# Expert stage: routing weights spread by DMA from DRAM instead of by selection products, and the elementwise work dealt out anew

**Profile.** The page is one execution under the profiler, slowest core; times in us unless marked ns, Lnnn a source line. Parts: engine busy times, 40 slices in busy tenths (PEclk is TensorE's granted clock), DMA queues, the critical chain, the costliest instruction groups (busy, mean ns, idle before and its releaser), DMA issues. The chain is left out here.

```text
span 579.6 us, 8898 instructions
## 1 busy us (share of the span) xinstructions
PE 509.3 (88%) x3044; PEld 401.7 (69%) x3044; DVE 394.0 (68%) x1045; ACT 308.2 (53%) x510; POOL 167.8 (29%) x182
## 2 busy tenths in 40 slices
PE   4697999999986899789999999997858999999984
PEld 4365666766654678568778788686747888888873
DVE  6878788888794766886886866676555545556521
ACT  2685677777774356457556554532323445564440
POOL 5212222222212274364554556523110110101000
PEclk9999999999998799999999999996867999999998
DMA  3532122221300000000000000000000000000020
GB/s 101 155 105 80 49 78 74 85 84 52 126 1 20 0 2 0 1 0 2 1 1 1 1 1 2 0 1 1 1 0 1 1 1 0 0 2 1 1 64 9
DMA packets 14045, 15.98 MB, mean 28 GB/s; under 512 B 2442, under 2 KB 12212, under 8 KB 14004
## 3 DMA queue, kind: packets, MB, share of 16 engines
q1 hardware_dynamic: 13620, 15.14, 8.3%
q10 hardware_dynamic: 384, 0.33, 0.2%
HBM read 8.10 MB, written 1.06 MB: 16 GB/s over the span
## 5 line engine op out<-in xcount | busy, mean ns | idle before, releaser
L928 POOL TENSOR_TENSOR aw_lo<-aw,aw_hi 128x512 fp32r<-128x512 f32 x68 | 88.5, 1309 | 69.5 <-ACT aw_hi L1096 69.3
L497 DVE TENSOR_REDUCE a_mx<-a_ring 128x2 f32<-128x512 f32 x128 | 85.3, 684 | 24.1 <-PE a_ring L706 23.5
L588 ACT ACTIVATE a_pt<-a_st 128x512 f32<-128x512 f32 x128 | 74.1, 596 | 31.9 <-PE a_st L732 30.3
L1011 DVE TENSOR_TENSOR su<-sg,t_c 128x512 f32<-128x512 f32 x68 | 46.5, 684 | 35.3 <-PE t_c L1164 21.1
L706 PE MATMUL a_ring<-a_kblk,a_qs 96*128 96x512 f32 x128 | 63.8, 505 | 5.4 <-DMA a_kblk<-a_qk_lo 2.3
L1091 ACT ACTIVATE sg<-t_b 128x512 f32<-128x512 f32 x68 | 40.4, 594 | 51.6 <-PE t_b L1164 51.4
L732 PE MATMUL a_st<-a_qs,a_kblk 128*128 128x256 f32 x256 | 55.4, 301 | 4.7 <-ACT a_qs L580 2.4
L732 PEld LDWEIGHTS a_st<-a_qs,a_kblk 128*128 128x128 f32 x256 | 47.2, 196 | 17.0 <-ACT a_pt L588 7.6
L1096 ACT ACTIVATE aw_hi<-aw 128x512 fp32r<-128x512 f32 x68 | 42.4, 627 | 25.9 <-DVE aw L1020 25.2
L1020 DVE TENSOR_TENSOR aw<-su,t_a 128x512 f32<-128x512 f32 x64 | 44.0, 688 | 8.2 <-POOL aw_lo L928 1.5
L706 PEld LDWEIGHTS a_ring<-a_kblk,a_qs 96*128 96x128 f32 x128 | 25.9, 204 | 26.3 <-DVE a_mx L497 15.2
(11 more groups left out here) (296 smaller groups left out, 1171.4 us busy)
## 6 DMA issues: line engine op xcount, KB each, us to landing
a_qs<-a_qk_hi SPq DMA_DIRECT2D x16, 128.0 KB
a_kblk<-a_qk_hi SPq DMA_DIRECT2D x60, 32.0 KB
a_raw<-in_gu_dram SPq DMA_DIRECT2D x2, 576.0 KB, 3.7
a_qs<-a_qk_lo SPq DMA_DIRECT2D x8, 128.0 KB
a_wmod<-in_gu_dram SPq DMA_DIRECT2D x2, 512.0 KB, 3.5
a_kblk<-a_qk_lo SPq DMA_DIRECT2D x30, 32.0 KB
out_dram<-x SPq DMA_DIRECT2D x1, 896.0 KB, 4.6
x<-in_L_attn_q_dram SPq DMA_DIRECT2D x1, 768.0 KB, 4.4
```

Of the source, the lines that this page charges most:

```text
L497: nc.vector.tensor_reduce(mx[:, qt, g, 2 * ip:2 * ip + 2], ring[k % 2][:, :, :], AX.X, ALU.max).then_inc(s["max"], 1)
L588: nc.scalar.activation(pt[:, g % 2, nt, 2 * ip:2 * ip + 2, :], st[k % 2][:, :, :], ACT.Exp, scale=ATTN_SCALE).then_inc(s["pt"], 1)
L928: nc.gpsimd.tensor_tensor(aw_lo[:, n % HL, :], aw[:, n % AW, :], aw_hi[:, n % HL, :].bitcast(F32), ALU.subtract).then_inc(s["aw_lo"], 1)
L1011: nc.vector.tensor_tensor(su[:, n % SU, :], sg[:, n % 2, :], u_ps[n % 2][:, :], ALU.mult).then_inc(s["su"], 1)
```

**Old kernel.**

- median of 3 runs (lowest to highest): 581.76 us (581.09 to 583.95)
- the profiled execution's own time: 581.36 us
- its span in the profile: 579.6 us
- TensorE matmul busy: 509.3 us, 88%
- VectorE busy: 394.0 us, 68%
- ScalarE busy: 308.2 us, 53%
- GpSimd busy: 167.8 us, 29%
- mean granted TensorE clock: 0.95
- first to last down product of the expert stage: 207.3 to 374.3 us

**Task.**

```python
scores = sigmoid(flat @ gate_w.T)                    # tokens x 32
masked = scores * expert_mask                        # best 4 of 8 groups of experts
topk_w, topk_i = top_k(masked, 8)
topk_w = topk_w / clip(topk_w.sum(-1, keepdims=True), 1e-12)
combine = zeros((T, E)).at[arange(T)[:, None], topk_i].add(topk_w)
for e in range(E):                                   # every expert, for all tokens
    h = silu(flat @ wg[e].T) * (flat @ wu[e].T)
    out = out + combine[:, e:e+1] * (h @ wd[e].T)
out = out + silu(flat @ shared_gate_w.T) * (flat @ shared_up_w.T) @ shared_down_w.T
```

**Patch.** The routing weights of a step, transposed to 32 rows of 512 tokens, go to a DRAM tensor `ct_rows` by one DMA; for each pair two DMAs of 64 partitions each read one row spread over the partitions into `wbc`, a ring of four buffers. The selection products, the selection matrix and the split of the weights into high and low parts are gone. The weighing moves from VectorE to GpSimd; low parts of even turns and of the first twelve are formed by VectorE, the others by GpSimd. `AHEAD` goes from 4 to 6, the down products' lag from 3 to 4 turns, and some places of the routing, of the gate and of the output shift by a turn or two. The shared expert's product is written to `aw` directly, with no copy. The outputs of the first three steps are transposed into a bank that the selection products held. (Lines of the same form, and semaphore names, are left out.)

```diff
-            T["su"] = sb("su", [P, 5, N2])
+            T["su"] = sb("su", [P, 7, N2])
...
-    AHEAD = 4
-    SU, AW, HL = AHEAD + 1, 3, 4
+    AHEAD, LAG = 6, 4
+    SU, AW, HL, WB = AHEAD + 1, 3, 4, 4
...
-    c2 = tmp("c2", [P, NT, 2, E])
-    ct2 = tmp("ct2", [P, 2, N2], F32R)
-    sel = tmp("sel", [P, EP, P], F32R)
+    ct = tmp("ct", [E, 2, N2])
+    wbc = tmp("wbc", [P, WB, N2])
+    ct_rows = nc.dram_tensor("ct_rows", (STEPS, E, N2), F32, kind="Internal").ap()
...
-    w_ps = [banks["a"][:, i, :] for i in range(2)]
...
+    out_ps = [banks["a"][:, 0, :]] * (STEPS - 1) + [banks["o"][:, :]]
...
-        return max(min(i - 3, weighed(i - 2)), -1)
+        return max(min(i - LAG, weighed(i - LAG + 1)), -1)
...
-    def spot(q, p):
-
-        return p - 2 if q == 0 and p < 16 else p
...
+    def routed(n):
+
+        q, p = divmod(n, NP)
+        return EP * q + min(p + 1, EP)
+
+    def on_vector(n):
+
+        return n % 2 == 0 or n < 2 * AHEAD
+
+    def low_done(eng, n):
+
+        if n < 0:
+            return
+        own_lows = [m for m in range(n + 1) if on_vector(m) == on_vector(n)]
+        eng.wait_ge(s["lo_dve" if on_vector(n) else "lo_pool"], len(own_lows))
+
+    def low(eng, v, n):
+
+        eng.wait_ge(s["aw_hi"], n + 1)
+        need(eng, s["down"], n - HL + 1)
+        v.tensor_tensor(aw_lo[:, n % HL, :], aw[:, n % AW, :], aw_hi[:, n % HL, :].bitcast(F32),
+                        ALU.subtract).then_inc(s["lo_dve" if on_vector(n) else "lo_pool"], 1)
...
+            for q in range(STEPS):
+                sp.wait_ge(s["ct"], q + 1)
+                sp.dma_start(ct_rows[q], ct[:, q % 2, :]).then_inc(s["rows"], 16)
+                sp.wait_ge(s["rows"], 16 * (q + 1))
+                for p in range(EP):
+                    m = EP * q + p
+                    need(sp, s["aw"], m - WB + 1)
+                    for e in range(2):
+                        sp.dma_start(wbc[e * I:(e + 1) * I, m % WB, :],
+                                     ct_rows[q, 2 * p + e:2 * p + e + 1, :].to_broadcast([I, N2])).then_inc(s[f"wb{m % WB}"], 16)
...
-            def low(n):
-                pool.wait_ge(s["aw_hi"], n + 1)
-                need(pool, s["down"], n - HL + 1)
-                nc.gpsimd.tensor_tensor(aw_lo[:, n % HL, :], aw[:, n % AW, :], aw_hi[:, n % HL, :].bitcast(F32),
-                                        ALU.subtract).then_inc(s["aw_lo"], 1)
-
-            nc.gpsimd.memset(ct2[2 * E:P, :, :].bitcast(F32), 0.0).then_inc(s["below"], 1)
-            pool.wait_ge(s["below"], 1)
+            def weigh(n):
+
+                q, p = divmod(n, NP)
+                m = EP * q + p
+                low_done(pool, n - AW)
+                pool.wait_ge(s["su"], n + 1)
+                pool.wait_ge(s[f"wb{m % WB}"], 32 * (m // WB + 1))
+                nc.gpsimd.tensor_tensor(aw[:, n % AW, :], su[:, n % SU, :], wbc[:, m % WB, :], ALU.mult).then_inc(s["aw"], 1)
+
             linear.pool_weights(pool)
             slot.pool_begin(pool)
-            for n in range(PAIRS):
+            for n in range(PAIRS + 1):
                 q, p = divmod(n, NP)
-                if p == 0 and q + 1 < STEPS:
+                if p == 2 and q + 1 < STEPS:
                     norm_pool_rstd(nc, pool, s, "n", NT, T, N, q + 1)
                 if p == 11 and q == STEPS - 1:
                     norm_pool_rstd(nc, pool, s, "f", NT, T, N, 1)
-                low(n)
+                if n < PAIRS and p < EP:
+                    weigh(n)
+                if n > 0 and not on_vector(n - 1):
+                    low(pool, nc.gpsimd, n - 1)
             linear.pool(pool)
...
-                if p == 12:
+                if p == 11:
...
-                if p == 13:
...
-                    dve.wait_ge(s["cw"], n + 1)
-                    nc.vector.tensor_copy(c2[:, :, 0, :].bitcast(F32R), cw[:, :, :]).then_inc(s["c_hi"], 1)
-                    dve.wait_ge(s["c_hi"], n + 1)
-                    nc.vector.tensor_tensor(c2[:, :, 1, :].bitcast(F32R), cw[:, :, :], c2[:, :, 0, :], ALU.subtract).then_inc(s["c_lo"], 1)
...
 
                 dve.wait_ge(s["silu"], n + 1)
                 dve.wait_ge(s["u"], n + 1)
-                need(dve, s["aw"], n - SU + 1)
-                nc.vector.tensor_tensor(su[:, n % SU, :], sg[:, n % 2, :], u_ps[n % 2][:, :], ALU.mult).then_inc(s["su"], 1)
-
-            def weigh(n):
-
-                q, p = divmod(n, NP)
-                need(dve, s["aw_lo"], n - AW + 1)
-                dve.wait_ge(s["su"], n + 1)
-                if p < EP:
-                    dve.wait_ge(s["wb"], EP * q + p + 1)
-                    nc.vector.tensor_tensor(aw[:, n % AW, :], su[:, n % SU, :], w_ps[p % 2][:, :], ALU.mult).then_inc(s["aw"], 1)
+                if n % NP == EP:
+                    low_done(dve, n - AW)
+                    dst = aw[:, n % AW, :]
                 else:
-                    nc.vector.tensor_copy(aw[:, n % AW, :], su[:, n % SU, :]).then_inc(s["aw"], 1)
+                    if n >= SU and (n - SU) % NP < EP:
+                        dve.wait_ge(s["aw"], routed(n - SU))
+                    dst = su[:, n % SU, :]
+                nc.vector.tensor_tensor(dst, sg[:, n % 2, :], u_ps[n % 2][:, :], ALU.mult).then_inc(s["su"], 1)
...
-            spots = T["ident"][:, 0:2 * E].rearrange("r (l e) -> r l e", l=2).unsqueeze(3).to_broadcast([P, 2, E, I])
-            nc.vector.tensor_tensor(sel[:, :, :].rearrange("r p (e i) -> r (p e) i", e=2), spots[:, 0, :, :], spots[:, 1, :, :],
-                                    ALU.add).then_inc(s["sel"], 1)
...
             for n in range(PAIRS + TAIL):
                 if n < PAIRS:
                     gated(n)
                 if n < AHEAD:
-                    for p in ((10,), (11,), (12, 13), ())[n]:
+                    for p in ((10,), (11,), (12,), (), (), ())[n]:
                         route(0, p)
-                for m in weigh_at(n):
-                    weigh(m)
                 q, p = divmod(n, NP)
                 if q + 1 < STEPS:
-                    route(q + 1, spot(q, p))
+                    route(q + 1, p)
+                for m in weigh_at(n - 2):
+                    if on_vector(m):
+                        low(dve, nc.vector, m)
...
-                if q >= 1 and p == 4:
+                if q >= 1 and p == 5:
...
-                if p == 16:
+                if p == 14:
                     act.wait_ge(s["ct_ps"], n + 1)
-                    nc.scalar.activation(ct2[0:2 * E, n % 2, :], o_ps[0:2 * E, :], ACT.Copy).then_inc(s["ct"], 1)
+                    need(act, s["rows"], 16 * (n - 1))
+                    nc.scalar.activation(ct[:, n % 2, :], o_ps[0:E, :], ACT.Copy).then_inc(s["ct"], 1)
...
             def high(n):
-                act.wait_ge(s["aw"], n + 1)
+                if n % NP < EP:
+                    act.wait_ge(s["aw"], routed(n))
+                else:
+                    act.wait_ge(s["su"], n + 1)
                 need(act, s["down"], n - HL + 1)
                 nc.scalar.activation(aw_hi[:, n % HL, :], aw[:, n % AW, :], ACT.Copy).then_inc(s["aw_hi"], 1)
...
                 if n == AHEAD - 1:
-                    route(0, 16)
+                    route(0, 14)
                 for m in weigh_at(n - 1):
                     high(m)
                 q, p = divmod(n, NP)
                 if q + 1 < STEPS:
-                    route(q + 1, spot(q, p))
+                    route(q + 1, p)
...
-                if q >= 1 and p == 2:
+                if q >= 1 and p == 3:
...
                 if p == 5:
                     need(pe, s["n_h0"], NT * n)
-                    need(pe, s["o_free"], n - 1)
+                    need(pe, s["ct"], n)
                     for t in range(NT):
                         last = nc.tensor.transpose(o_ps[:, t * P:(t + 1) * P], h0[:, t, :], T["ident"][:, :])
                     last.then_inc(s["ht_ps"], 1)
...
-                if p == 16:
-                    pe.wait_ge(s["c_lo"], n + 1)
+                if p == 14:
+                    pe.wait_ge(s["cw"], n + 1)
                     pe.wait_ge(s["score"], n + 1)
                     for t in range(NT):
-                        last = nc.tensor.transpose(o_ps[0:2 * E, t * P:(t + 1) * P], c2[:, t, :, :].rearrange("p l e -> p (l e)"),
-                                                   T["ident"][:, :])
+                        last = nc.tensor.transpose(o_ps[0:E, t * P:(t + 1) * P], cw[:, t, :], T["ident"][:, :])
                     last.then_inc(s["ct_ps"], 1)
...
-            def weights(n):
-
-                q, p = divmod(n, NP)
-                if p < EP:
-                    if p == 0:
-                        pe.wait_ge(s["ct"], q + 1)
-                    need(pe, s["aw"], n - 1 if p >= 2 else n - 2)
-                    nc.tensor.matmul(w_ps[p % 2][:, :], sel[:, p, :], ct2[:, q % 2, :], start=True, stop=True).then_inc(s["wb"], 1)
-
...
-                pe.wait_ge(s["aw_lo"], n + 1)
+                low_done(pe, n)
...
             def output(q):
```

(38 more changed lines are left out.)

**After the run.** The kernel now needs 3.1% more time.

| | before | changed |
|---|---|---|
| median | 582.7 us (581.09 to 583.95, 4 runs) | 600.62 us (600.37 to 600.77, 4 runs) |
| span of the profiled execution | 579.6 us | 599.0 us |
| mean granted TensorE clock | 0.95 | 0.928 |
| last up product of turn 17 starts | 241.4 us | 258.9 us |
| turns 17 to 67 (the last up products' starts) | 127.2 us | 128.3 us |

The changed kernel is slower: ratio 1.0309, 95% interval 1.0278 to 1.0339. Turns count from 0; their starts are read in the timeline. By turn 17 the changed kernel is 17.5 us behind; over the next 50 turns, in which it has 48 products less, it gains nothing.

The account below looks back on a forecast made before the run. TensorE was taken to bound the expert stage: 581.8 us less 14.9 for the removed products plus 4.5 lost at the start gives 571.4, with a little back from waits 571.0 us, range 564.5 to 578.0.

Parts of the forecast that it names:

- TensorE bounds the stage, and 64 products are worth 14.9 us: Expert stage: TensorE's matmuls, one every 0.23 us, are the bound; removing 64 selection products saves 14.9 us.
- Both other engines fit beside the shorter period, GpSimd with 32 us of work a step against TensorE's 38: Expert stage, per step of 17 pairs: GpSimd's weighings and low parts take 32 us plus a norm, against 38 us.
- The later steps keep the gain: Expert steps after the first: weights come two to three pairs ahead, enough for two transfers, so the saving stands.
- The start loses 4 to 5 us net: Start of the expert stage: first down product at about 218 us instead of 207; net loss 4 to 5 us.
- its first wait: At the start, GpSimd's next norm root stands behind two weighings, ending near 210 us, not 204.9; VectorE and TensorE wait.
- the catch-up: After the late start: slower too, with two low parts of 1.00 us each on VectorE per turn; within the net loss.
- The strongest way to the other side: GpSimd slowed to 1.7 us, 590 us: Expert stage: GpSimd slows from 1.27 to 1.7 us beside VectorE, 42 us a step plus norm; 590 us; slower 0.08.

**Why the prediction was wrong.**

It forecast 571 us; the change took the kernel from 582.7 to 600.6 us. **The main cause is the new deal of the elementwise work**, with the weighing on GpSimd and the low parts shared between VectorE and GpSimd: with that put back (VectorE weighs, GpSimd forms every low part, the norm's root ahead of it), and the weights still spread by DMA, the kernel took 581.85 us, 18.8 us less. Of that, 14.1 us lie ahead of turn 17 (turns count from 0, so it is the first of the second step) and 3.8 us in the 50 turns behind it. The part ahead of turn 17 comes from the order of work and a thin ring under the new deal, not from slow engines: with the new deal kept, the norm's root first and the ring of weighed tiles five deep, turn 17 came at 245.3 us, with VectorE weighing at 244.8, in the changed kernel at 258.9. On the old deal the spread by DMA is a draw: 581.85 us against 582.48 before, so it costs about as much as the 64 products were worth.

- *TensorE bounds the stage, and 64 products are worth 14.9 us.* Supported, though the near match of the number owes something to luck. With the products gone, nobody waiting for weights and the old deal of work, the kernel took 565.9 us, 16.5 us less than before. But turns 17 to 67 gave 8.2 us where their 48 products are worth 11.0 (48 x 0.23), and turn 17 came 7.4 us earlier where its 16 products are worth 3.7; that kernel also waits for no routing weights at its start.
- *Both other engines fit beside the shorter period, GpSimd with 32 us of work a step against TensorE's 38.* The sum nearly held: with the measured means it is 16 weighings of 1.43 us and 8.5 low parts of 1.32, 34 us. The reading under it was wrong. The prediction took VectorE's 1.00 us for a 128x512 operation with two SBUF operands as its undisturbed time, since GpSimd's operation beside it was not slowed. It was VectorE that was: with GpSimd standing still the same operation took 0.69 us, beside GpSimd VectorE's took up to 1.8, and GpSimd's 1.29 grows to 1.75 at worst, 1.43 on average for the weighing. The Trainium skill ("SBUF — State Buffer", section "Who interferes with whom") says that a VectorE instruction with two SBUF inputs contends with a GpSimd instruction that reads SBUF. It calls the port pair that the two share an exclusive lock, and says that issue order decides which of them blocks. The traces agree: in the kernel before, VectorE's operation, begun at 306.82 us behind GpSimd's, ended at 307.82, 0.55 us after GpSimd's end at 307.27; in the changed kernel the two ended at 289.84 and 290.40, 0.56 us apart; and where VectorE's began first, at 275.28 us, it took 0.68 us and GpSimd's behind it 1.62.
- *The later steps keep the gain.* This step failed: turns 17 to 67 took 128.3 us after 127.2, where 48 products fewer should have given 11. TensorE waited 12.6 us in them, for low parts and for the gate's copies, and after such waits the clock fell (0.62 from 290 to 293 us; 0.95 on average between 247 and 390 us, 1.00 in the kernel before). Adding up busy time left out the order: a pair's chain from product to product now goes through GpSimd for the weighing, and in odd turns a second time for the low part, in order with its other work. A ring of five weighed tiles, a down lag of five turns, and the removal of the transfers (one run) each left these turns at 128 to 132 us; with VectorE weighing from SBUF they took 124.5, from PSUM 119.0. Which part of the new deal costs them most, the slowed operations or the longer chain, stays open; more slack of these kinds is not the cure.
- *The start loses 4 to 5 us net.* This step failed too, and it is the largest miss: its first wait was right, its size was not, and the catch-up behind it was wrong. The norm's root did stand behind the first two weighings, and TensorE waited 14.1 us for it; it ended at 212.8 us instead of near 210, and the first down product came at 223.1 instead of 218. The two transfers took 7.1 us together, just above the upper end of the estimate (2 to 3.5 us each). Then the catch-up was priced by work, "two low parts of 1.00 us each on VectorE" a turn, with no wait in it. It ran as a loop instead: two weighings, a rounding, VectorE's routing and a low part, through a ring of three tiles, 4.2 to 8.4 us a turn. By turn 17 the kernel was 17.5 us behind, 21.2 with the 3.7 us of products it should have saved, where the forecast had 4 to 5. With the root put first turn 17 came 5.1 us earlier, ScalarE's roundings then holding up the routing for 8.2 us; with five weighed tiles as well, 13.6 us earlier, and the kernel took 586.2 us, 14.4 less than the changed kernel.
- *The strongest way to the other side: GpSimd slowed to 1.7 us, 590 us.* It named the right pair of engines. The mean was only 1.43 us, though, and 17.5 us of the loss were there by turn 17, so this way gives the sign of the outcome by another path than the one that the runs showed.

**What to carry to other kernels.**

When work moves to another engine, write down that engine's whole instruction order and look for what now stands behind the first late input: here a 1.02 us root and two roundings behind one transfer chain were enough to stop TensorE for 14 and 8 us. A catch-up phase is priced as a loop through its smallest ring, not as the sum of its operations. And an operand moved from PSUM to SBUF can make a VectorE operation collide with GpSimd, so an operation's cost beside another engine is read from its shortest and its longest run, not from one row.

**What the runs showed of the hardware that was not expected.**

- VectorE's 128x512 product took 675 to 690 ns with one operand in PSUM, in kernels where GpSimd formed all the low parts beside it, and 682 to 1805 ns with both in SBUF (mean 981); GpSimd's low parts then took 1479 ns on average instead of 1305.
- Spreading one row over 64 partitions moved 128 KB in 2.9 us from issue to landing (median of 128); from the write's issue to the first weighing it was 7.1 us, with both transfers of a pair needed.
- The transfers ran at about 92 GB/s through the later turns with no slowdown that the stage times show: 128.3 us with them, 128.5 without (one run).
- After the 14 us pause TensorE's products came every 0.43 us (granted clock 0.50), and every 0.23 us again from 219.2 us on (1.00).
